# A recommender tower: top layers with the batch on partitions, another order of their products, and part of the row-number add on GpSimd

## The edit

GpSimd's memset of the ones in `tt` goes to VectorE, its memset of one row of `zx` goes ahead of the gathers, and GpSimd adds the first unit's eight columns of row numbers itself. The second layer multiplies with `h1` as the stationary operand, so that its result has the batch on partitions; its bias is copied into the sums' bank first. Rectifier, third layer and sum are one VectorE instruction, and a transpose turns the four columns of scores into rows. The products of the top layers are laid into other steps. For the last tile, the dense part of the first layer is copied in by ScalarE. Two products that spread weights are cut into one per chunk.

```diff
 gpsimd
             pool.memset(zx[:, :], 0.0).then_inc(cleared, 1)
+            pool.memset(zx[96:97, :], 1.0).then_inc(cleared, 1)
             pool.memset(mx[:, :, :], 0.0).then_inc(cleared, 1)
-            pool.memset(tt[:, :, PR + 1], 1.0).then_inc(cleared, 1)
-            pool.wait_ge(idx_ready, 1)
+            pool.wait_ge(ld_rel, 16)
+            pool.wait_ge(ld_first, 16)
+            pool.tensor_tensor(idx[:, 0:N0], rel[:, :, :, :].rearrange("p t c s -> p (t c s)")[:, 0:N0],
+                               first[:, :, :, :].rearrange("p t c s -> p (t c s)")[:, 0:N0], ALU.add
+                               ).then_inc(idx_first, 1)
+            pool.wait_ge(idx_first, 1)
             for u in range(NU):
                 k0, nk = kof(u)
+                if u == 1:
+                    pool.wait_ge(idx_ready, 1)
                 for k in range(k0, k0 + nk):
                     pool.indirect_dma_start(emb[:, k, :], None, table,
...
-                if u == 0:
-                    pool.memset(zx[96:97, :], 1.0).then_inc(cleared, 1)
 tensor
             def top2(t, c):
...
-                for o in range(H2 // P):
-                    mm = pe.matmul(h2_sums(t, o), w2s[:, c, o * P:(o + 1) * P], h1[:, c, :],
...
+                mm = pe.matmul(h2_sums(), h1[:, c, :], w2s[:, c, :], start=False, stop=(c == KH - 1),
+                               skip_group_check=True)
...
-            def top3(t):
...
+            def turn_scores():
+
+                pe.wait_ge(y_ready, NT)
+                pe.transpose(po[0:NT, 0:P], ycol[:, :], pa("ident")).then_inc(y_turned, 1)
+
+            def last_weights():
...
-                if 0 <= t and k == 1:
-                    flat_linear(t, 2)
-                if 0 < t and k == 2:
+                if 0 < t < NT - 1 and k == 0:
+                    top2(t - 1, 0)
+                    top2(t - 1, 1)
                     top2(t - 1, 2)
                     top2(t - 1, 3)
+                if 0 <= t and k == 1:
+                    flat_linear(t, 3 if inner else 2)
                 if inner and k == 2:
                     shuffle(i - 1)
                     z_transposes(t)
                 if inner and k == 3:
-                    top1(t, 0)
+                    top1(t, 2)
...
                 if i == NU:
                     top1(NT - 2, 2)
-                    top1(NT - 2, 3)
                 if 0 <= i - 1 < NU and not (inner and k == 2):
                     shuffle(i - 1)
-                if 0 <= t and k == 1:
+                if i == NU:
+                    top1(NT - 2, 3)
+                if t == NT - 2 and k == 1:
                     flat_linear(t, 3)
+                if inner and k == 2:
+                    top1(t, 0)
                 if inner and k == 3:
-                    top1(t, 1)
+                    top1(t, 3)
...
-                if 0 < t < NT - 1 and k == 0:
-                    top2(t - 1, 0)
-                    top2(t - 1, 1)
+                if inner and k == 0:
+                    flat_linear(t, 2)
...
-                if 0 < t and k == 2:
-                    top3(t - 1)
-                if inner and k == 3:
-                    top1(t, 2)
-                    top1(t, 3)
+                if inner and k == 2:
+                    top1(t, 1)
...
             flat_linear(NT - 1, 4)
-            top1_dense()
             top2(NT - 2, 0)
             top2(NT - 2, 1)
+            top2(NT - 2, 2)
+            top2(NT - 2, 3)
             z_transpose_last(0)
             z_transpose_last(1)
             z_transpose_last(2)
-            top2(NT - 2, 2)
-            top2(NT - 2, 3)
             top1_last(0)
             top1_last(1)
-            top3(NT - 2)
             top1_last(2)
...
-            top3(NT - 1)
+            turn_scores()
 scalar
+            def put_b2(t):
...
+                    act.wait_ge(y_ready, t)
+                act.activation(h2_sums(), rep[:, 0:H2], ACT.Copy).then_inc(b2_put, 1)
+
+            def put_dense(o):
...
+                act.activation(h1_sums(t, o), dsum[:, o, t * TILE:(t + 1) * TILE], ACT.Copy).then_inc(dense_put, 1)
...
-                if 0 < t and k == 0:
-                    relu1_tile(t - 1)
-                if 0 < t and k == 2:
-                    relu2(t - 1)
+                if inner and k == 3:
+                    relu1_tile(t)
+                    put_b2(t)
+                if i == NU:
+                    relu1_tile(NT - 2)
+                    put_b2(NT - 2)
                 if -1 <= i and 0 < i + 1 < NU:
                     put_bias(i + 1, 0)
                     put_bias(i + 1, 1)
...
-            relu2(NT - 2)
+            put_b2(NT - 1)
...
-            relu2_last()
 vector
+            def score(t):
...
+                dve.scalar_tensor_tensor(out=h2[:, :], in0=h2_sums(), scalar=0.0, in1=rep[:, H2:2 * H2],
+                                         op0=ALU.max, op1=ALU.mult, accum_out=ycol[:, t:t + 1]).then_inc(y_ready, 1)
...
-                dve.tensor_tensor(idx[:, :], rel[:, :, :, :].rearrange("p t c s -> p (t c s)"),
+                dve.tensor_tensor(idx[:, N0:], rel[:, :, :, :].rearrange("p t c s -> p (t c s)")[:, N0:],
...
+            def ones_column():
+                dve.memset(tt[:, :, PR + 1], 1.0).then_inc(ones_set, 1)
...
-                done("sel0", spread(CHUNKS[0]))
+                for c in CHUNKS[0]:
+                    last = spread([c])
+                done("sel0", last)
...
+                if 0 < t < NT - 1 and k == 0:
+                    score(t - 1)
+                if 0 <= t < NT - 2 and k == 2:
+                    znt_scale(t)
+                if 0 <= t < NT - 2 and k == 3:
+                    add_dense(t)
                 if 0 <= i + 2 < NU:
                     products(i + 2)
```

More of the change, by code:

```diff
@@ L69 @@
 KH = H1 // P
+N0 = 2 * len(CHUNKS[0])
 PACK_A = [("ident", P), ("block", P), ("wst", E), ("wssel", NCH * PR), ("selmask", NCH * SW), ("eps", 1)]
@@ L174, in build @@
         oinv = sb("oinv", [P, 1])
-        yrow = wl[0:1, 6, :]
+        rep = wl[:, 6, :]
+        ycol = sb("ycol", [P, NT])
+        yrow = wl[0:NT, 7, 0:TILE]
         zs = [dts[:, i, :].rearrange("p (g b) -> p g b", b=TILE) for i in range(2)]
@@ L179, in build @@
         h1 = wl[:, 2, :].rearrange("p (o b) -> p o b", b=TILE)
-        h2 = wl[:, 3, 0:H2].rearrange("p (o b) -> p o b", b=TILE)
+        h2 = wl[:, 3, 0:H2]
         zn = wl[:, 4, 0:USED]
@@ L195, in build @@
                               "ld_bs", "cleared"))
+        ones_set = sem("ones_set")
         ld_wl = [sem(f"ld_wl{h}") for h in range(2)]
@@ L200, in build @@
         rows_placed = sem("rows_placed")
-        idx_ready = sem("idx_ready")
+        idx_first, idx_ready = sem("idx_first"), sem("idx_ready")
         gathered = [sem(f"gathered{u}") for u in range(NU)]
@@ L216, in build @@
                              "zn_ready", "znt_done", "znt_ready"))
-        h1_done, h1_ready, h2_done, h2_ready, y_done, y_ready = (
-            sem(n) for n in ("h1_done", "h1_ready", "h2_done", "h2_ready", "y_done", "y_ready"))
+        h1_done, h1_ready, h2_done, y_ready = (
+            sem(n) for n in ("h1_done", "h1_ready", "h2_done", "y_ready"))
         stored = sem("stored")
         bias_put = sem("bias_put")
-        znt_part, h2_half = sem("znt_part"), sem("h2_half")
+        y_turned, y_copied = sem("y_turned"), sem("y_copied")
+        znt_part, dense_put, b2_put = sem("znt_part"), sem("dense_put"), sem("b2_put")
         def kof(u):
@@ L230, in h1_sums, with h2_sums @@
             if t == NT - 1:
-                return (pq[:, 0:P], pw[0][:, 0:P], pw[1][:, 0:P], pv[:, 0, 0:P])[o]
+                return (pq[:, 2 * P:3 * P], pw[0][:, 0:P], pw[1][:, 0:P], pv[:, 0, 0:P])[o]
             return ph[:, o * P:(o + 1) * P]
[L234 to L238, removed]
+        def h2_sums():
+            return ph[:, 0:H2]
         def zt_last(c):
@@ L262, in build @@
         PES = numbered(
-            "wsct", "g", "x", "g31", "bs", "xt", "xs", "wx")
+            "wsct", "g", "x", "g31", "bs", "xt", "xs", "wx", "rep")
         AS = numbered(
             "table", "wsce", "xstd", "xn", "xt", "xs", "xrows", "wx0", "wx",
-            "m0", "m1", "m2", "m3")
+            "m0", "m1", "m2", "m3", "rep")
         @block.sync
@@ L311, in _ @@
             sp.dma_start(w2s[:, :, :], w2).then_inc(ld_w2, 16)
-            sp.wait_ge(y_ready, NT)
-            sp.dma_start(out, yrow[:, :]).then_inc(stored, 16)
+            sp.wait_ge(y_copied, 1)
+            sp.dma_start(out.rearrange("o (t b) -> (o t) b", b=TILE), yrow[:, :]).then_inc(stored, 16)
             sp.wait_ge(stored, 16)
@@ L321, in _ @@
             pool.wait_ge(cleared, 1)
+            pool.memset(zx[96:97, :], 1.0).then_inc(cleared, 1)
+            pool.wait_ge(cleared, 2)
             pool.memset(mx[:, :, :], 0.0).then_inc(cleared, 1)
-            pool.wait_ge(cleared, 2)
-            pool.memset(tt[:, :, PR + 1], 1.0).then_inc(cleared, 1)
             pool.wait_ge(cleared, 3)
```

(93 more changed lines are left out.)

## The computation

```python
e = stack([tbl_f[ids[:, f]] for f in range(26)], axis=1)          # 512 x 26 x 64
x = layer_norm(dense @ Wd.T, gd, bd)                               # 512 x 128
y = layer_norm(einsum('bnd,ed->bne', e, Ws), gs, bs)
y = layer_norm(einsum('bne,pn->bep', y, Wsi), gsi, bsi)            # 512 x 128 x 32
T = concatenate([x[:, None, :], swapaxes(y, 1, 2)], axis=1)
Z = einsum('bnd,bmd->bnm', T, T)
z = layer_norm(Z[:, TRIL_I, TRIL_J] @ Wl.T, gl, bl)                # 384 columns are used
h = maximum(concatenate([z, dense], axis=1) @ W_top1 + b_top1, 0)  # 512 x 512
h = maximum(h @ W_top2 + b_top2, 0)                                # 512 x 256
out = h @ W_top3                                                   # 512 x 1
```

## Where the time went without the edit

| What | Value |
|---|---|
| median of three runs | 176.19 us (175.63 to 176.22) |
| the profiled execution | 175.74 us |
| span of its trace | 173.6 us |
| busy: TensorE, VectorE, ScalarE, GpSimd | 149.1, 110.7, 86.6, 103.5 us |
| gathers on GpSimd: number, mean, idle time before them | 104, 964 ns, 32.2 us |
| chain that ended last: GpSimd, issue, TensorE | 54%, 18%, 21% |

### Its profile

The page is one execution under the profiler, slowest core; times in us unless marked ns, Lnnn a source line. Parts: engine busy times, 40 slices in busy tenths (PEclk is TensorE's granted clock), DMA queues, the critical chain, the costliest instruction groups (busy, mean ns, idle before and its releaser), DMA issues.

```text
span 173.6 us, 5283 instructions
## 1 busy us (share of the span) xinstructions
PE 149.1 (86%) x2181; PEld 101.7 (59%) x2181; DVE 110.7 (64%) x255; ACT 86.6 (50%) x220; POOL 103.5 (60%) x112
## 2 busy tenths in 40 slices
PE   0398999988866889996799999979998998899995
PEld 0293545455545556645668757666965656484693
DVE  0763593998477878659287947777887459641511
ACT  2103855045786576545436747546647456822231
POOL 6778777777777777777777777777777300000000
PEclk9999999999975999999789999999999999999999
DMA  5947667484321345111111112111121100000000
GB/s 158 312 154 226 178 198 182 112 179 107 84 45 27 83 103 189 40 26 30 26 30 28 30 26 35 23 32 25 26 30 26 23 4 4 0 4 6 0 0 0
DMA packets 6965, 12.21 MB, mean 70 GB/s; under 512 B 2445, under 2 KB 2701, under 8 KB 6718
## 3 DMA queue, kind: packets, MB, share of 16 engines
q1 hardware_dynamic: 3470, 8.41, 16.3%
q0 software_dynamic: 3328, 3.41, 10.5%
q10 hardware_dynamic: 144, 0.05, 0.1%
HBM read 11.87 MB, written 0.00 MB: 68 GB/s over the span
## 4 chain that ended last, share of the span: by engine, by line
POOL 54%; PE 21%; issue 18%; DMA 3%; ACT 2%; DVE 1%; POOLq 1%; ACTq 0%; DVEq 0%
POOL emb L330 53%; PE po L433 4%; PE pv L388 2%; PE ph L495 2%; PE ph L470 2%; PE pg L405 2%; DMA emb<-table,idx 1%; PE pw L377 1%; DMA first<-starts 1%; PE po L439 1%; PE pg L420 1%; PE ph L506 1%; PE pq L357 1%; PE pw L482 1%; POOLq L91 1%
## 5 line engine op out<-in xcount | busy, mean ns | idle before, releaser
L330 POOL DMA_INDIRECT emb<-table,idx x104 | 100.2, 964 | 32.2 <-issue 31.2
L938 DVE TENSOR_REDUCE vary<-sq 128x16 f32<-128x512 f32 x32 | 20.4, 678 | 9.7 <-ACT sq L696 9.4
L377 PE MATMUL pw<-sel,emb 128*128 128x192 f32 (+4 forms) x128 | 21.6, 312 | 1.4 <-DVE emb L930 1.3
L357 PE MATMUL pq<-g,embt 128*128 128x128 f32 x104 | 17.0, 308 | 5.8 <-ACT embt L679 5.7
L696 ACT ACTIVATE sq<-pv 128x512 f32<-128x512 f32 x32 | 17.3, 592 | 9.4 <-PE pv L388 9.3
L918 DVE TENSOR_TENSOR prod<-pq,emb 128x384 f32<-128x384 f32 (+1 forms) x16 | 9.5, 591 | 18.9 <-PE pq L357 18.9
L377 PEld LDWEIGHTS pw<-sel,emb 128*128 128x128 f32 x128 | 19.1, 190 | 4.0 <-DVE emb L930 2.9
L948 DVE TENSOR_TENSOR tt<-pv,invy 128x512 f32<-128x512 f32 x32 | 20.6, 687 | 0.6
L388 PE MATMUL pv<-wt,wvf 64*128 64x512 f32 x64 | 20.9, 686 | 0.0
L357 PEld LDWEIGHTS pq<-g,embt 128*128 128x128 f32 x104 | 14.7, 212 | 9.5 <-ACT embt L679 7.5
L405 PEld LDWEIGHTS pg<-tt 128*32 128x32 f32 x1024 | 11.2, 109 | 13.1 <-issue 12.7
(11 more groups left out here) (148 smaller groups left out, 204.3 us busy)
## 6 DMA issues: line engine op xcount, KB each, us to landing
wl<-wlt SPq DMA_DIRECT2D x8, 256.0 KB, 3.0
emb<-table,idx POOLq DMA_INDIRECT x104, 2.5
mw<-wlt SPq DMA_DIRECT2D x4, 256.0 KB
wb<-wlt SPq DMA_DIRECT2D x3, 256.0 KB, 3.6
w1s<-w SPq DMA_DIRECT2D x3, 256.0 KB, 2.7
b_sb<-pack_b SPq DMA_DIRECT2D x1, 648.5 KB, 7.4
dts<-denset SPq DMA_DIRECT2D x1, 512.0 KB, 6.1
w1s<-w SPq DMA_DIRECT2D x1, 512.0 KB, 8.0
```

The lines of the kernel that those rows point to most:

```text
L330: pool.indirect_dma_start(emb[:, k, :], None, table, bass.IndirectOffsetOnAxis(ap=idx[:, k:k + 1], axis=0)).then_inc(gathered[u], 16)
L357: mm = pe.matmul(pq[:, c * P:(c + 1) * P], embt[u % 2][:, c * P:(c + 1) * P], g2[:, :], start=True, stop=True)
L377: mm = pe.matmul(pw[(t * UPT + mm_) % 2][:, (lo - UR * mm_) * PR:(hi - UR * mm_) * PR], lhs, sel[:, c, lo - b0:hi - b0, :].rearrange("p j ...
L938: dve.tensor_reduce(vary[u % 2][:, s * UR:(s + 1) * UR], sq[:, s, :].rearrange("p (b q) -> p b q", q=PR), AX.X, ALU.add).then_inc(vary_rea ...
```

## A guess before measuring

GpSimd's 104 serial gathers were taken to bound the kernel until 130.51 us, then TensorE. Terms of 0.5 + 0.9 + 1.1 + 0.4 + 0.7 + 0.5 + 0.1 = 4.2 us, cut to 3.8 for overlap, gave 172.4 us (170.8 to 174.6).

## On the chip

New time over old: 1.032, so slower.

| What | Before | Changed |
|---|---|---|
| median | 176.2 us (175.63 to 177.4, 4 runs) | 182.5 us (180.6 to 182.61, 4 runs) |
| ratio | | 1.032, 95% interval 1.024 to 1.041 |
| span of the trace | 173.6 us | 180.7 us |
| busy: TensorE, GpSimd | 149.1, 103.5 us | 150.7, 102.2 us |

What follows compares the result with a forecast made beforehand.

Steps and rivals of the forecast that it cites:

- The step that failed: Second-last unit's transposes, 130.51 us: tile 1's second-layer products would fill the 0.71 us wait for the gather.
- The rival that the prediction named: Each fourth step: first-layer sums, rectifier and bias copy hold up the next unit's bias; 177.4 us, chance of slower 0.06.
- The terms behind the transposes: From the second-last unit's transposes to the end: moved or shortened top-layer work, credited 3.7 us in all.
- 0.9 up to the next expansion: Behind the second-last unit's transposes: 1.05 us of first-layer products leaves that stretch, credited 0.9 us.
- 1.1 from the last unit's transposes to its expansion: At 145.3 us: 1.05 us of products, a 0.99 us rectifier wait and a 0.60 us score product go; credited 1.1.
- 1.7 behind that: Tail: earlier last shuffle 0.4, second-layer half into layer-norm wait 0.7, tile 2's score on VectorE 0.5, merged end pass 0.1.
- The gathers: On GpSimd: one-row memset goes ahead of the first gather, strided memset to VectorE; 0.5 us in all.
- the add on GpSimd: Before the first gather: replaces a hand-over that leaves 0.92 us idle, so no loss was counted.

## Afterwards

### Why the prediction was wrong

The prediction forecast 172.4 us, and the kernel took 182.5. The main cause is the new order of the top layers' work inside the loop of steps: with the old order put back there, and all else of the change kept, the kernel took 172.51 us. With GpSimd's old start in both, the old order took 174.31 us and the new one 183.42 (its longest run left out). So the order costs 9 to 10 us either way.

- The step that failed is that the transposes of the second-last unit would still wait for their gather, at 130.5 us, so that work moved in front of them would fill a wait of 0.71 us. That holds only while four steps, one tile of the batch, are shorter than their 26 gathers, 32.5 us at 1.25 us each. They took 31.8 us, with 30.1 of TensorE's work in them, and after the change 34.6, with 29.7. The transposes came at 141.5 us and waited for nothing. That is a loss of 11.0 us up to there. The prediction looked at a row that waits for a gather and took that wait as given. The four steps before it were only 32.5 - 31.8 = 0.7 us shorter than their gathers, and the two new waits in each tile, 1.55 and 1.66 us, push them past.

- Where the idle time came from: each engine takes its instructions in the order of the program, and a call that waits holds up all behind it. In the third step of a tile a first-layer product was put ahead of the quadratic products of a later unit, and it waits 1.55 us for VectorE to scale the layer norm. With the quadratic products put ahead of it alone the kernel took 178.0 us (177.7 without its longest run). In the fourth step the rectifier was put ahead of the next unit's bias copies on ScalarE, and it waits for the sums that VectorE makes of the step's last first-layer product; the expansion then waits 1.66 us for the bias copy. With the bias copies put ahead of the rectifier alone it took 174.2 to 178.9 us, with both moved 174.6 (174.2 without the longest run). So the two waits make some 8 of the 10 us; the rest is not divided. The Trainium skill, "Trainium Architecture — The Big Picture", section "Inside one NeuronCore", says that each engine has its own instruction stream and that the engines meet only at semaphores; the two waits, 1.55 and 1.66 us, agree with that.

These are rows of the changed kernel behind the two waits, from its timelines of 116 to 128 and of 130 to 135 us. VectorE scales the layer norm (L1016) behind its normalising of a unit (L969):

```profile
121.66 1.29 DVE L969 TENSOR_TENSOR tt<-pv,invy 128x512 f32<-128x512 f32 x2
...
122.86 1.04 DVE L1016 TENSOR_SCALAR wl<-po,b_sb 128x128 f32<-128x128 f32 x3
...
123.96 0.94 PE L469 MATMUL ph<-wl,w1s 128*128 128x128 f32 x6 [1.55 <-DVE wl L1016]
```

```profile
130.50 1.29 DVE L969 TENSOR_TENSOR tt<-pv,invy 128x512 f32<-128x512 f32 x2
131.96 0.18 ACT L741 ACTIVATE zx<-pg 64x32 f32<-64x32 f32 x1
132.53 0.69 DVE L1182 TENSOR_TENSOR wl<-ph,dsum 128x512 f32<-128x512 f32 x1 [0.75 <-PE ph L469]
133.26 0.63 ACT L752 ACTIVATE wl<-wl 128x512 f32<-128x512 f32 x1 [1.12 <-DVE wl L1182]
133.79 0.37 ACT L766 ACTIVATE ph<-wl 128x256 f32<-128x256 f32 x1
134.10 1.10 ACT L716 ACTIVATE pv<-bias 128x512 f32<-128x512 f32 x2
```

ScalarE is idle for 1.12 us, waiting for VectorE's sums (L1182), with the two bias copies (L716) behind the rectifier (L752); VectorE had read the sums that they overwrite by 131.8 us (L969).

- About 1.2 of the 11.0 us is clock and not waiting. From the expansion at 134.83 us to the second-last unit's transposes the changed kernel took 6.63 us, at a mean granted clock of 0.74; with both calls moved the same work took 5.39 us (125.50 to 130.89) at 1.00 and without the wait in front.

- The rival that the prediction named, first-layer sums and rectifier in order ahead of the bias copy, did happen, in each fourth step. It was priced at 177.4 us, and a slower kernel was given a chance of 0.06. The other half, the layer-norm scaling and the first-layer product in each third step, was not seen, and the chance was far too small: no row was held against the claim that the steps had time to spare.

- The terms behind the transposes held nearly one for one, taken in three groups. The prediction took 3.7 us off the 43.1 us from there to the end, and 3.9 came off: 0.95 for 0.9 up to the next expansion, 1.03 for 1.1 from the last unit's transposes to its expansion, 1.87 for 1.7 behind that. The single terms of the last group were not measured alone. That the kernel with the old loop order landed on the forecast time is luck: it has tile 1's second layer behind the transposes again and takes 40.6 us from there to the end, not 39.2, but its transposes came 1.1 us earlier than before the change, where 0.5 was counted.

- The gathers were undersized at 0.5 us: the last one started 1.4 us earlier. The prediction counted no gain for the add on GpSimd, but it took 0.21 us, and the first gather came 0.54 us earlier; the gathers' mean also fell from 964 to 959 ns, 0.5 us over 104 of them. With the old loop order the kernel with GpSimd's new start was 1.8 us faster than the one with the old (172.5 against 174.3 us); how much of that the gathers make is open, since in the one trace with the old start no gather held up the second-last unit's transposes, and that trace had started 2.5 us late.

- A late start was the rival cause (in the changed kernel's trace the first transposes came at 18.4 us, before the change at 16.3), and as the main cause it falls: with GpSimd's old start put back alone the first transposes started at 16.3 us again, and the kernel still took at least 181.96 us in every run. What a late start adds to the 182.5 us is open.

### What to carry to other kernels

Where two streams run side by side, here gathers and compute, the slack of the faster one is the length of its round against the other's: read it from a window over a whole round, not from one wait. Before a call is moved ahead in an in-order engine, look up what it waits for and when that ends; a call that waits belongs behind what later rounds need, even where its own result is wanted soon. When a change in several parts loses, put back one part at a time: here the order cost some 10 us and hid the 3.7 us that the rest gained.

### What the runs showed of the hardware that had not been expected

The dense rows' products early in the kernel, 128x512 each, ran at about half pace in some executions. Their weight loads, from the timeline of the changed kernel, are 0.85 us apart and later 0.43:

```profile
13.87 0.34 PEld L551 LDWEIGHTS pv<-dts,w1s 128*128 128x128 f32 x1 [0.52 <-issue]
14.72 0.34 PEld L551 LDWEIGHTS pv<-dts,w1s 128*128 128x128 f32 x1 [0.52 <-issue]
...
17.17 0.19 PEld L551 LDWEIGHTS pv<-dts,w1s 128*128 128x128 f32 x1 [0.40 <-issue]
17.60 0.19 PEld L551 LDWEIGHTS pv<-dts,w1s 128*128 128x128 f32 x1 [0.24 <-issue]
```

Before the change they were 0.43 us apart from the second on. Three of the eight traces show the slow pace, with both fronts and both loop orders among them, and in those the first transposes come at 18.4 to 18.9 us in place of 15.7 to 16.3. The clock that the trace records as granted is 1.00 from 13 to 17 us in all eight. The Trainium skill, "TensorE: Matmul & The Clock Gate", section "Seeing it yourself", warns that the clock events in a trace have been seen to be unreliable; half the pace beside a recorded 1.00 agrees with that, but no run shows that the clock is the cause. A loop that is shorter than its gathers makes up for a part of such a start: the kernel with the old loop order and the old front started its transposes 2.5 us later than the kernel before the change (18.8 against 16.3 us) and was 1.7 us later at the second-last unit's (132.2 against 130.5), where it waited for no gather.

The time behind a wait can be slower too. Behind the wait of 1.66 us that ended at 134.83 us in the changed kernel, the granted clock fell to 0.63 and then 0.52 of full speed, towards the lower of its two levels, 1.2 GHz; in these windows of two microseconds the clock stands behind GpSimd's busy time:

```profile
136.00:138.00 2.00, 2.00 (x67) 1.62 (x67) 1.65 (x4) 1.43 (x4) 0.00 (x0) 0.63 0.00 0
138.00:140.00 2.00, 2.00 (x9) 1.93 (x9) 1.72 (x4) 0.49 (x2) 0.00 (x0) 0.52 0.03 8
140.00:142.00 2.00, 2.00 (x23) 1.60 (x25) 0.34 (x1) 0.34 (x2) 0.00 (x0) 1.00 0.00 0
```

The contraction there took 2.45 us, where the same one took 1.33 us at full clock. The same wait at 100.28 us was not followed by a lower clock, so it isn't certain to come. In the traces of the four kernels that have such waits of 1.55 to 1.66 us, with or just behind six of twelve the granted clock fell below 0.7. That the waits bring it is not shown: the kernel before has a stretch at 0.56 to 0.58 (84 to 88 us) with no such wait.
